# Attention block with projection and weighted-sum matmuls issued one at a time

## The diff under test

The position list now has one step for each matmul of a fill (spread over 0 to 0.94 of the stage) and one for each matmul of the weighted sum (over 0.1 to 0.95), where a fill was one step and the weighted sum went out whole behind the third step. Fills of V are spread as four for each head instead of 6, 5, 5 and none, and the loads of the V weights are moved to fit. The evacuation of the weighted sum on VectorE moves from the fifth step of the stage to the last weighted-sum step. Which matmuls are computed, their operands and their banks stay as they were.

```diff
--- before.py
+++ after.py
@@ -26,7 +26,7 @@
 
 QB_ORDER = (3, 0, 2, 1)
 QK_PER_STAGE = (2, 2, 2, 2)
-V_PER_STAGE = ((0, 2, 2, 2), (1, 1, 1, 2), (1, 1, 1, 2), (0, 0, 0, 0))
+V_PER_STAGE = ((0, 0, 2, 2), (1, 1, 1, 1), (1, 1, 1, 1), (1, 1, 1, 1))
 
 SEMS = (
 
@@ -89,13 +91,19 @@
         return out
 
     def _steps(self, k, fills):
-        steps = [((i + 0.1) / len(fills), 0, ("F", f)) for i, f in enumerate(fills)]
+        steps = []
+        for i, f in enumerate(fills):
+            for kt in range(16):
+                steps.append((0.94 * (i + (kt + 0.5) / 16) / len(fills), 0, ("F", (f, kt))))
         if k < len(self.blocks):
             n = len(self.units[k])
             steps += [((i + 0.5) / n, 1, ("S", i)) for i in range(n)]
         if k > 0:
             n = len(self.units[k - 1])
             steps += [(0.2 + 0.8 * (i + 0.5) / n, 2, ("T", i)) for i in range(n)]
+        if k > 1:
+            n = 4 * self.blocks[k - 2][1] + 4
+            steps += [(0.1 + 0.85 * (i + 0.5) / n, 3, ("W", i)) for i in range(n)]
         return [s for _, _, s in sorted(steps)]
 
 
@@ -244,26 +252,25 @@
 
         @block.tensor
         def _(pe):
-            def fill(f):
+            def fill(f, kt):
                 kind, which, part = plan.fills[f]
                 bank = pp[6 + f % 2]
-                if f >= 2:
+                if kt == 0 and f >= 2:
                     pe.wait_ge(S["fev"], f - 1)
                 if kind == "V":
-                    if part == 0:
+                    if part == 0 and kt == 0:
                         pe.wait_ge(S["wv"], 16 * (which + 1))
-                    for kt in range(16):
-                        mm = pe.matmul(out=bank[:], lhsT=XNT[:, kt, part * 128:(part + 1) * 128],
-                                       rhs=WV[:, kt, :], start=(kt == 0), stop=(kt == 15))
+                    mm = pe.matmul(out=bank[:], lhsT=XNT[:, kt, part * 128:(part + 1) * 128],
+                                   rhs=WV[:, kt, :], start=(kt == 0), stop=(kt == 15))
                 else:
                     s = panel_slot(kind, which)
-                    if part == 0:
+                    if part == 0 and kt == 0:
                         pe.wait_ge(S["wp%d" % s], 16 * (which // 2 + 1))
-                    for kt in range(16):
-                        mm = pe.matmul(out=bank[:], lhsT=WP[s][:, kt, :],
-                                       rhs=XNT[:, kt, part * 512:(part + 1) * 512],
-                                       start=(kt == 0), stop=(kt == 15))
-                mm.then_inc(S["fill"], 1)
+                    mm = pe.matmul(out=bank[:], lhsT=WP[s][:, kt, :],
+                                   rhs=XNT[:, kt, part * 512:(part + 1) * 512],
+                                   start=(kt == 0), stop=(kt == 15))
+                if kt == 15:
+                    mm.then_inc(S["fill"], 1)
 
             pe.wait_ge(S["idn"], 16)
             for i in range(17):
@@ -284,7 +291,8 @@
                     pe.wait_ge(S["xtd"], 2 * i)
                     pe.wait_ge(S["xta"], 2 * i)
                     for f in plan.start[i - 1]:
-                        fill(f)
+                        for kt in range(16):
+                            fill(f, kt)
 
             def score(k, i):
                 h, qb = plan.blocks[k]
@@ -318,35 +326,37 @@
                                    rhs=IDN, start=True, stop=True)
                 mm.then_inc(S["turn"], 1)
 
-            def weigh(k):
+            def weigh(k, kt):
                 h, qb = plan.blocks[k]
                 nd, na = evac_counts(plan.first[k + 1])
-                pe.wait_ge(S["evd"], nd)
-                pe.wait_ge(S["eva"], na)
-                if k > 0:
-                    pe.wait_ge(S["av"], k)
-                if h % 4 == 0 and qb == QB_ORDER[0]:
-                    pe.wait_ge(S["fev"], plan.fill_at["V", h // 4, 15] + 1)
-                for kt in range(4 * qb + 4):
-                    q0 = max(0, kt - 4 * qb) * 128
-                    mm = pe.matmul(out=pp[5][:, q0:512],
-                                   lhsT=V[(h // 4) % 2][:, kt, (h % 4) * 128:(h % 4 + 1) * 128],
-                                   rhs=turned(k)[:, kt, q0:512], start=(kt == 0), stop=(kt == 4 * qb + 3))
-                mm.then_inc(S["pv"], 1)
+                if kt == 0:
+                    pe.wait_ge(S["evd"], nd)
+                    pe.wait_ge(S["eva"], na)
+                    if k > 0:
+                        pe.wait_ge(S["av"], k)
+                    if h % 4 == 0 and qb == QB_ORDER[0]:
+                        pe.wait_ge(S["fev"], plan.fill_at["V", h // 4, 15] + 1)
+                q0 = max(0, kt - 4 * qb) * 128
+                mm = pe.matmul(out=pp[5][:, q0:512],
+                               lhsT=V[(h // 4) % 2][:, kt, (h % 4) * 128:(h % 4 + 1) * 128],
+                               rhs=turned(k)[:, kt, q0:512], start=(kt == 0), stop=(kt == 4 * qb + 3))
+                if kt == 4 * qb + 3:
+                    mm.then_inc(S["pv"], 1)
 
             for k, steps in enumerate(plan.stages):
-                for n, (what, i) in enumerate(steps):
+                for what, i in steps:
                     if what == "F":
-                        fill(i)
+                        fill(*i)
                     if what == "S":
                         score(k, i)
                     if what == "T" and i > 0:
                         turn(k - 1, i - 1)
-                    if n == 2 and k >= 2:
-                        weigh(k - 2)
+                    if what == "W":
+                        weigh(k - 2, i)
                 if k > 0:
                     turn(k - 1, len(plan.units[k - 1]) - 1)
-            weigh(NBLK - 1)
+            for kt in range(4 * QB_ORDER[-1] + 4):
+                weigh(NBLK - 1, kt)
 
             for i in range(17):
                 if i < 16:
@@ -519,8 +529,8 @@
                     act.activation(out=FAC[(k - 1) % 2][:, 0:nu], in_=DIF[:, 0:nu],
                                    func=AF.Exp).then_inc(S["fac"], 1)
                 for what, i in steps:
-                    if what == "F":
-                        evac_fill(i)
+                    if what == "F" and i[1] == 15:
+                        evac_fill(i[0])
                     if what == "S":
                         expo(k, i)
                     if what == "T" and i > 1 and (plan.first[k - 1] + i) % 2 == 1:
@@ -681,7 +691,7 @@
                         scale(k - 1, i)
                         if i > 1 and (plan.first[k - 1] + i) % 2 == 0:
                             evac_turned(k - 1, i - 2)
-                    if n == 4 and k >= 2:
+                    if what == "W" and i == 4 * plan.blocks[k - 2][1] + 3:
                         evac_weighed(k - 2)
                 if k > 0:
                     n = len(plan.units[k - 1])
@@ -987,8 +997,10 @@
             load_panels(0)
             for h in range(1, 16):
                 load_panels(h)
-                if h in (1, 5, 9):
-                    load_v((h + 3) // 4)
+                if h == 1:
+                    load_v(1)
+                if h in (6, 10):
+                    load_v((h + 2) // 4)
             pool.wait_ge(S["fill"], len(plan.fills))
             for g in range(4):
                 pool.dma_start(out=WO[:, 4 * g:4 * g + 4, :], in_=wo[:, 4 * g:4 * g + 4, :],
```

## The computation

```python
# per core: x is [2048, 2048], 16 heads of 128
Xn = layernorm(x) * ln_g + ln_b
Q, K, V = heads(Xn @ Wq + bq), heads(Xn @ Wk + bk), heads(Xn @ Wv + bv)
A = softmax(causal(Q @ K.T / sqrt(128)))
x = layernorm(x + merge(A @ V) @ Wo + bo)
gate, up = x @ dequant(Wg).T, x @ dequant(Wu).T      # 4-bit codes, a scale for each 32
x = layernorm(x + (gelu(gate) * up) @ dequant(Wd).T)
```

## Baseline

| what | before |
|---|---|
| median of 3 runs | 7579.57 us (7577.85 to 7891.49) |
| profiled execution, its own time | 7556.7 us |
| span of the slowest core in it | 7555.2 us |
| TensorE matmuls busy | 6917.3 us, 92% of the span |
| VectorE busy / ScalarE busy | 3610.1 us / 1218.8 us |
| fills of K and Q (L263), 2048 matmuls | 575.1 us busy |
| fills of V (L256), 1024 matmuls | 292.2 us busy |
| scores (L300), 640 matmuls | 218.8 us busy |
| turned units (L316), 2176 matmuls | 249.7 us busy |

### Profiler output for the unedited kernel

How to read it: one execution, slowest core, us unless ns; L and a number is a source line. 1 busy time by engine, 2 the same in 40 slices (tenths; PEclk the granted TensorE clock), 3 DMA queues, 4 the chain that set the end, 5 groups by cost and what they waited for, 6 DMA issues and landing times.

```text
span 7555.2 us, 91342 instructions; the slowest of 8 cores (7536.3 to 7555.2 us)
## 1 busy us (share of the span) xinstructions
PE 6917.3 (92%) x32896; PEld 3165.8 (42%) x32896; DVE 3610.1 (48%) x6706; ACT 1218.8 (16%) x2709; POOL 195.5 (3%) x253
## 2 busy tenths in 40 slices
PE   5777777776898999999999999999999999999999
PEld 2333333333443444444444444444444444444444
DVE  4444444445566777777777777611112221111223
ACT  5443343444210000000000000100000000000001
POOL 0000000000210000000000000000000000000000
PEclk8888889887899999999999999999999999999999
DMA  4110010003487777767778877622211122212212
GB/s 112 28 25 17 14 28 14 14 14 68 118 207 171 174 176 170 164 151 166 173 176 177 179 173 162 194 105 78 78 73 73 67 90 78 78 73 76 75 67 90
DMA packets 189940, 787.20 MB, mean 104 GB/s; under 512 B 65216, under 2 KB 73536, under 8 KB 108352
## 3 DMA queue, kind: packets, MB, share of 16 engines
q1 hardware_dynamic: 155952, 697.39, 29.6%
q0 software_dynamic: 33552, 83.97, 11.1%
HBM read 726.84 MB, written 239.08 MB: 128 GB/s over the span
## 4 chain that ended last, share of the span: by engine, by line
PE 85%; DVE 5%; DMA 4%; issue 3%; ACT 3%; DVEq 0%; SPq 0%; ACTq 0%; POOLq 0%
PE pp L408 43%; PE pp L431 23%; PE pp L263 7%; PE pp L256 4%; PE pp L362 3%; PE pp L316 2%; DVE cst L615 2%; PE pp L332 1%; DMA mem<-usc 1%; PE pp L300 1%; DMA mem<-dsc 1%; ACT mem L498 1%; ACT mem L509 1%; DVE mem L647 1%; DVE mem L742 1%
## 5 line engine op out<-in xcount | busy, mean ns | idle before, releaser
L408 PE MATMUL pp<-mem 128*128 128x512 bf16 x16384 | 3545.9, 379 | 12.6 <-DVE mem L788 12.6
L408 PEld LDWEIGHTS pp<-mem 128*128 128x128 bf16 x16384 | 1603.5, 98 | 1949.6 <-issue 20.6
L431 PE MATMUL pp<-mem 128*128 128x512 bf16 x8192 | 1780.4, 380 | 36.8 <-DVE mem L788 18.6
L431 PEld LDWEIGHTS pp<-mem 128*128 128x128 bf16 x8192 | 801.1, 98 | 1012.9 <-issue 55.6
L788 DVE TENSOR_TENSOR mem<-mem,pp 128x512 bf16<-128x512 bf16 x512 | 350.3, 686 | 1774.7 <-PE pp L408 1767.7
L558 ACT ACTIVATE mem<-pp 128x512 bf16<-128x512 f32 x512 | 305.6, 597 | 4925.7 <-PE pp L408 4738.0
L819 DVE TENSOR_TENSOR mem<-pp,mem 128x512 f32<-128x512 f32 x1024 | 702.1, 690 | 810.0 <-PE pp L431 761.4
L742 DVE SCALAR_TENSOR_TENSOR mem<-mem 128x1024 bf16<-128x1024 fp8e4 x768 | 919.2, 1221 | 158.9 <-DMA mem<-usc 61.9
L615 DVE TENSOR_REDUCE cst<-pp 128x1 f32<-128x512 f32 (+3 forms) x640 | 376.7, 607 | 797.6 <-PE pp L300 441.1
L316 PE MATMUL pp<-cst,mem 128*128 128x128 bf16 x2176 | 249.7, 242 | 406.7 <-ACT mem L509 213.0
L263 PE MATMUL pp<-mem 128*128 128x512 bf16 x2048 | 575.1, 444 | 0.0
(11 more groups left out here) (58 smaller groups left out, 2027.8 us busy)
## 6 DMA issues: line engine op xcount, KB each, us to landing
wspg<-mem SPq DMA_DIRECT2D x128, 1024.0 KB, 9.0
mem<-wspg SPq DMA_DIRECT2D x128, 1024.0 KB, 4.8
mem<-gsc SPq DMA_DIRECT2D x64, 1024.0 KB, 12.4
mem<-usc SPq DMA_DIRECT2D x64, 1024.0 KB, 12.6
mem<-dsc SPq DMA_DIRECT2D x64, 1024.0 KB, 10.9
wspd<-mem SPq DMA_DIRECT2D x64, 1024.0 KB, 7.5
mem<-wspd SPq DMA_DIRECT2D x64, 1024.0 KB, 8.9
mem<-x SPq DMA_DIRECT2D x32, 1024.0 KB, 6.8
```

The source lines that it names most:

```text
L408: mm = pe.matmul(out=pp[2 * m + ts][:], lhsT=WG[b % 2][m][:, kt, n2 * 128:(n2 + 1) * 128], rhs=H1T[:, kt, ts * 512:(ts + 1) * 512], start= ...
L431: mm = pe.matmul(out=pp[4 + hb][:], lhsT=INTER[:, kt, tt * 128:(tt + 1) * 128], rhs=WD[:, kt, hb * 512:(hb + 1) * 512], start=(kt == 0), s ...
```

## Measured

Run time went down by 5.5%.

The kernel after takes 0.9453 of the time of before, 95% interval 0.9416 to 0.9491: 7580 us become about 7165 us. (The median of its first four executions, 7491.99 us, is no measure of it: two of them had a mean granted TensorE clock of 0.84 to 0.91, against 0.98 in the others, so the ratio compares the undisturbed ones only, 7154.37 to 7185.3 us after and 7577.85 to 7580.56 us before.) The profiled execution took 7154.37 us, with a span of 7152.8 us.

The account below looks back on a forecast made before the run. No engine was taken as full in attention, but TensorE, with its waits, as setting the end there. 7579 - 315 (waits) - 110 (clock) = about 7150 us, with 6990 to 7340 us holding it 8 times in 10.

Parts of the forecast that it names:

- The waits: In attention, fill matmuls between units cover three quarters of TensorE's 423 us of waits: 315 us off.
- The clock: In attention, a steadier TensorE is granted more clock; 2688 fill matmuls gain two thirds of 160 us: 110 us.
- The way to the other side: In attention, short waits at each step keep the clock low: fills cost 270 us more, 7850 us; slower, chance 0.04.

## Review

### Why the prediction was right

- **Which way, and how far.** The forecast was 7150 us, and the kernel took 0.9453 of its old time, about 7165 us. The main cause is the one it named: matmuls of the projections now stand a few at a time, mostly one to four (the forecast had two to five), between the units of the attention chain, so TensorE has work while VectorE and ScalarE work off a unit that it has just sent. Spreading the projections alone ended attention at 1593 us against 1933 us before and 1521 us with the whole change, 83% of the gain. Putting them back into closed groups of 16 with all else kept took attention back to 1813 us.
- **The waits: a term sized too large.** The forecast took three quarters of 423 us of TensorE waits (from 140 to 1820 us), 315 us. Over the whole of attention they fell from 470.5 to 252.0 us, by 218 us, which is 46%. What stayed was 167 us of waits for ScalarE's evacuation of turned units, of 213 us. It is no shortage of work to put between: ScalarE takes its instructions in order, and the evacuation stood behind an exponential that waited for VectorE's maximum, 1.65 us in the case looked at. With the evacuation put one step earlier in ScalarE's order, this wait was gone and attention ended 136 us earlier still. The Trainium skill, page "PSUM — Partial Sum Buffer", section "Engine vs sequencer instructions", says that the queues of ScalarE and VectorE are strictly first in, first out; this trace agrees for ScalarE, by that 1.65 us with a ready evacuation behind it.
- **The clock: a term sized too small.** The forecast gave 110 us to it. The same 32896 matmuls were busy 6916.8 us before and 6733.9 us after, 183 us less, and the clock granted from 140 us to the end of attention went from 0.84 to 0.94. The reasoning held: the rows of before show TensorE at its lower level, 1.2 GHz, behind some of its pauses (projection matmuls 0.43 us apart behind a wait of 1.88 us, against 0.22 us at 2.4 GHz). The forecast was too small because it counted fills alone, and only two thirds of what they could gain. Not all of the 183 us is clock: a matmul that stands alone is counted for 0.38 us, 0.16 us more than one whose successor follows at once, so each pause adds about that much busy time. 419 pauses became 234, which makes about 30 us, an estimate. That fewer pauses raise the clock, rather than the new order as such, shows in the spread order with every evacuation done twice: 126 us more of waits, clock from 0.96 down to 0.92 (260 to 1460 us), and 78 us more busy time, of which about 15 us by the same estimate come from 92 more pauses. Whether long groups of matmuls issued without a break cost clock by themselves as well is not excluded; it would be the smaller part. The Trainium skill, "TensorE: Matmul & The Clock Gate", Part 1, says "the default state is throttled, and activity releases the throttle"; the clocks of one stretch of 120 us, 0.84 with 89 us busy before and 0.99 with 98 us after, agree.
- **The sum.** 315 + 110 = 425 us was forecast, 218 + 183 = 401 us was found in the busy time and waits of one core, whose span fell by 395 us. That the total was this close is luck: the two errors, 97 us too much and 73 us too little, point opposite ways.
- **The way to the other side** (a short wait at each small step, with the lower clock throughout) did not come. The waits became fewer: those for the exponential went from 73 to 6 and those for ScalarE's evacuation from 161 to 136.
- **What the forecast did not separate.** It took the whole change as one. Put back alone, the closed weighted sums cost 64 us of attention and the uneven V projections 7 us, which is no more than cores differ by. With the projections closed again, the other two parts together were still worth 120 us.

### What to carry to other kernels

Where one engine alternates between long independent bursts and short units that depend on others, cut the independent work into single instructions and deal it out between the units; first count the wait that this can cover, and then look in the helpers' own queues for instructions that stand behind another wait. Here the filler on TensorE took only 46 of 213 us of such waits away. On TensorE, add to the waits saved the clock that comes back with them: here 183 us of busy time for 218 us of waits. And before work is dealt out over a stage, see what waits for its last piece: one split of the V projections could not run at all with the weighted sums spread, as an evacuation waited for the last matmul of a sum that itself waited for work behind that evacuation. The effect of a change to one stage is read best from the moment at which that stage ends.

### What the runs showed of the hardware

- Attention lost clock with short pauses alone. In the kernel before no wait of TensorE from 260 to 1820 us was longer than 2.2 us (core 5), and the clock there was 0.85. What follows one of them on core 5:

```profile
542.34 0.58 PE L316 MATMUL pp<-cst,mem 128*128 128x128 bf16 x4 [1.88 <-ACT mem L509]
542.72 0.63 PE L300 MATMUL pp<-mem 128*128 128x512 bf16 x1
543.15 2.34 PE L263 MATMUL pp<-mem 128*128 128x512 bf16 x5
```

  One matmul of 512 columns is counted for 0.63 us, and five for 2.34 us, so they are 0.43 us apart. Earlier in the same timeline 16 of them take 3.62 us, 0.22 us apart. The spacing doubles from the upper level of the clock to the lower.
- In the profiled execution of the kernel with ScalarE's evacuation moved, cores ran in one of two ways through attention, in pairs. From 260 to 1460 us core 7 had 0.97, and core 4:

```profile
260.00:1460.00 1200.00, 1122.89 (x5986) 540.45 (x5986) 735.39 (x1786) 650.26 (x1666) 16.83 (x32) 0.81 0.12 23
```

  Core 4 was busy for 1123 of 1200 us, more than core 7 with 1052, and still ended fewer matmuls, 5986 against 6543. Cores 0, 1, 6 and 7 had 0.97 there and cores 2 to 5 had 0.81 to 0.82. From 5600 to 7100 us it was the other way round: 0.81 to 0.82 on cores 0, 1, 6 and 7, and 1.00 on cores 2 to 5. In the profiled execution of the kernel after all eight cores had 1.00 in that stretch. The Trainium skill, "TensorE: Matmul & The Clock Gate", Part 1, tells of a peak-current limiter that takes a whole die to 13/16 of the clock (0.81) under dense matmuls on three or more of its cores. The level agrees with these rows; the extent does not, as here two cores of each die were held and two were not.
